# A block of a transformer with linear attention, an LSTM and an FP4 FFN: z, the additive mask and GpSimd's x1 rows at other places of the step, and two VectorE operands from PSUM to SBUF

## The chip, the cores and the metric

The kernel runs on one core of a Trainium2 chip. The metric is the device time of one execution in microseconds (us), as the median of several runs. Engines are called TensorE (PE in the profile; PEld is its weight load), VectorE (DVE), ScalarE (ACT), GpSimd (POOL) and SyncE (SP, which issues the DMAs).

## What is computed

x has 64 sequences of 64 rows of 256 values. Cut to what matters:

```python
# 1. causal attention over the word rows and one image key (16 heads of 16)
a = attention(x @ c_attn_w + b, image key and value from cond) @ c_proj_w + b
# 2. linear attention on a: q = relu(a Wq.T + bq), k = relu(a Wk.T + bk), v = a Wv.T + bv
y = (q (k.T v)) / max(q . sum(k), 1e-6) + a
x1 = x + (y - mean(y)) / sqrt(var(y) + 1e-5) * gamma + beta
# 3. an LSTM over the 64 rows, then a gated FFN on activations and weights
#    rounded to FP4 in blocks of 16
out = x1 + ffn(lstm(x1, cond))
```

## The kernel before

The kernel works in two loops. The first makes x1, the second runs the LSTM and the FFN. The change touches the first only.

**Tiles and steps.** The 4096 rows are 32 tiles of 128 rows (two sequences each). Each engine has its own program, an endless-looking `step(tiles)` that `pipeline` calls 36 times. In step n five tiles are in work: `t1` is tile n, `t2` tile n-1, up to `t5`, tile n-4. So t1 is in its projections to q, k, v and its scores; t2 in the softmax and the product with v; t3 in the normalisation of heads (o_norm) and the output projection; t4 in the linear attention, the residual sum and the statistics; t5 in the last normalisation (z, zg, x1). The order of work on each engine is the order in which `step` writes it out; engines meet only at semaphores (`wait_ge`, and `after`, which is a wait on an earlier tile that frees a buffer). Counts of a semaphore go with the tile's number.

**Precision.** Products are made in f16 with a high and a low part. For nearly every operand ScalarE copies the high part out of PSUM (`hi`), and VectorE subtracts it from the same PSUM rows and writes the low part (`lo`). For q and k the two parts stand in `qk16`, [128, 32 heads, 4 slots, 16]: ScalarE writes slot 0 (qk_hi), and for each half VectorE writes the low part (L1371) and a second copy of the high part (L1372). TensorE then transposes them.

**One step on the engines**, in the order of their programs, where the change and the prediction touch it:

- TensorE: x transposes (wait for `masked` of the tile before), linear_kv(t4), qkv(t1) (waits for `xT_lo`), outer(t4), transposes of the probabilities of t2 (wait for `p_lo`), transposes of q and k of t1 (wait for `qk_split`), linear_out(t4) (waits for `kv_masked`), transposes of o_norm, attend(t2), the transposes of the second half of the probabilities and scores(t1, 0) (wait for the kT and qT copies), project(t3), x1 transposes of t5, y transposes of t3, attend, scores(t1, 1), linear_q(t3) (waits for `yT_lo`).
- VectorE: xT_lo, the reciprocals and sums of t3 (L1346, L1350), o_norm (L1358, L1361), in the first nine steps a weight chore (rounding a weight to FP4, or a low part), the qk split, kv_bd of t4 (L1378, L1379), z of t5 (L1386), v_lo, the additive mask `add_mask` of t1 (L1398), den of t4 (L1403, waits for linear_out), the kT copy (L1408), 1/den, ctx, onT_lo, a copy of pT, masked(t1, 0), pT again, the statistics of t4 (L1432), the first maximum, mean and variance, yT_lo, masked(t1, 1), the second maximum (L1325), x1T_lo of t5.
- GpSimd: shift(t2, 1) (L604: subtract the row maximum, half the heads), probs_lo(t2, 0) and (t2, 1) (L611; wait for `p_hi`, which ScalarE makes), the image key of t1, then zg and x1 of t5 (L627, L632), x + beta of t4 (xb), the residual sum of t4 (`res_rows`), 1/sqrt of its variance (`rstd`), shift(t1, 0).
- ScalarE: exponentials of the shifted halves, p_hi, the high parts (qk_hi is L1054), the q2, k2, v2 copies, the qT copy (L1121), y_rows, yT_hi.

`add_mask` has one buffer; its sources are `mask_in`, loaded by DMA, and `causal`. `o_rec`, the reciprocals of the softmax sums, is a slice of PSUM bank 5. The scalars of z are the mean (`mean_var`) and `rstd`.

Of the kernel before, what the change touches and what calls it, by code (L numbers as in the profile page):

```python
# [31 lines left out]
S = 64  # L32
D = 256
H = 16
# [3 lines left out]
P = 128  # L38
# [60 lines left out]
def after(eng, sem, value):  # L99

    if isinstance(value, int) and value <= 0:
        return
    eng.wait_ge(sem, value)
# [82 lines left out]
def program(nc, ctx, inp, out):  # L186
# [3 lines left out]
    def sb(name, shape, dt=F32):  # L190
        return ctx.enter_context(nc.sbuf_tensor(name, shape, dt))
# [73 lines left out]
    row_max = sb("row_max", [P, H])  # L265
    p16 = sb("p16", [P, 2, H, KEYS], F16)
    pT = sb("pT", [KEYS, 2, 2, 4, P], F16)
    o_rec = bank[5][:, 512 - H:512]
    o_sum = sb("o_sum", [P, H, HD])
    o_rows = sb("o_rows", [P, H, HD])  # L270
    onT16 = sb("onT16", [P, 2, D], F16)
# [171 lines left out]
    def mask_count(t):  # L443

        c = 32 * (t.b // 2 + 1)
        return c if t.loop is None else t.loop * 32 + c
# [122 lines left out]
    def _(pool):  # L569
# [42 lines left out]

        def step(tiles):
            t1, t2, _, t4, t5 = tiles
            if t2:
                shift(t2, 1)
                probs_lo(t2, 0)
                probs_lo(t2, 1)
            if t1:

                after(pool, s["scores_ps"], t1.count(2, 2, back=1))
                pool.tensor_copy(kT[:, :, :, S:KEYS].rearrange("p h b o -> p h (b o)"),
                                 kimgT[:, :, bass.ds(t1.number() * 2, 2)]).then_inc(s["kimg_in"], 1)
            if t5:

                pool.wait_ge(s["z_ready"], t5.count())
                pool.tensor_tensor(zg_rows[:, :], z_rows[:, :], gamma_sb[:, :], ALU.mult).then_inc(s["zg_ready"], 1)  # L627
                pool.wait_ge(s["zg_ready"], t5.count())
                pool.wait_ge(s["xb_ready"], t5.count())
                after(pool, s["x1_ps"], t5.count(back=1))  # L630
                after(pool, s["x1_stored"], t5.count(per=16, nth=16, back=1))
                pool.tensor_tensor(x1_rows[:, :], zg_rows[:, :], xb_rows[:, :], ALU.add).then_inc(s["x1_ready"], 1)  # L632
            if t4:
                pool.wait_ge(xres_loaded, t4.count(per=16, nth=16))
                after(pool, s["x1_ready"], t4.count(back=1))
                pool.tensor_tensor(xb_rows[:, :], x_res[:, :], beta_sb[:, :], ALU.add).then_inc(s["xb_ready"], 1)
                if t4.loop is None and t4.b in SCALE_AT:
                    k = SCALE_AT[t4.b]
                    f, n = FP4_JOBS.index(k), N_FP4[k]
                    pool.wait_ge(s["quant_w"], Fp4.STEPS * (f + 1))  # L640
                    pool.tensor_tensor(blocks(fp4_w[k].value, n), blocks(fp4_w[k].value, n), spread(fp4_w[k].scale, n),
                                       ALU.mult).then_inc(s["scaled_w"], 1)

                pool.wait_ge(s["ctx_div"], t4.count())
                pool.wait_ge(s["y_sb"], t4.count())
                after(pool, s["z_ready"], t4.count(back=1))
                pool.tensor_tensor(res_rows[:, :], ctx_rows[:, :], y_rows[:, :], ALU.add).then_inc(s["resid"], 1)
                pool.wait_ge(s["mean_ready"], t4.count())
                pool.tensor_tensor(var_eps[:, :], mean_var[:, 1:2], eps_ln[:, :], ALU.add).then_inc(s["var_ready"], 1)
                pool.wait_ge(s["var_ready"], t4.count())  # L650
                pool.tensor_tensor(rstd[:, :], var_eps[:, :], neg_half[:, :], ALU.pow).then_inc(s["rstd_ready"], 1)
            if t1:
                shift(t1, 0)
# [540 lines left out]
    def _(dve):  # L1194
# [140 lines left out]
        def step(tiles):  # L1335
# [5 lines left out]
            if t3:  # L1341

                dve.wait_ge(s["o_copied"], t3.count())
                after(dve, s["o_norm"], t3.count(back=1))
                for h0, ps in ((0, o_ps5), (O_SLOTS, o_ps1)):
                    last = dve.reciprocal(o_rec[:, h0:h0 + ps.shape[1]], ps[:, :, 0, HD])  # L1346
                last.then_inc(s["o_sums"], 1)
                for h0, ps in ((0, o_ps5), (O_SLOTS, o_ps1)):
                    r = slice(h0, h0 + ps.shape[1])
                    last = dve.tensor_tensor(o_sum[:, r, :], ps[:, :, 0, 0:HD], o_sum[:, r, :], ALU.add)  # L1350
                last.then_inc(s["o_added"], 1)
            if t3:

                dve.wait_ge(s["o_sums"], t3.count())
                dve.wait_ge(s["o_added"], t3.count())
                after(dve, s["onT_ps"], t3.count(back=1))
                h = H // 2
                dve.tensor_tensor(o_rows[:, 0:h, :], o_sum[:, 0:h, :], o_rec[:, 0:h, None].to_broadcast([P, h, HD]), ALU.mult)  # L1358
                for e in range(2):
                    r = slice(h + 4 * e, h + 4 * e + 4)  # L1360
                    last = dve.tensor_tensor(o_rows[:, h:H, :].rearrange("p (r e) d -> p e r d", e=2)[:, e], o_sum[:, r, :],  # L1361
                                             o_rec[:, r, None].to_broadcast([P, 4, HD]), ALU.mult)
                last.then_inc(s["o_norm"], 1)
            chore(t1, 0)
            if t1:

                dve.wait_ge(s["qk_hi"], t1.count())
                heads = bank[2].rearrange("p (h d) -> p h d", d=HD)
                for h0, lo_at, hi_at in ((0, 2, 1), (H, 1, 2)):
                    r = slice(h0, h0 + H)  # L1370
                    dve.tensor_tensor(qk16[:, r, lo_at, :], heads[:, r, :], qk16[:, r, 0, :], ALU.subtract)  # L1371
                    dve.tensor_copy(qk16[:, r, hi_at, :], heads[:, r, :]).then_inc(s["qk_split"], 1)  # L1372
            if t4:

                dve.wait_ge(s["kv_ps"], t4.count())
# [4 lines left out]
                                             head_col[:, None, :].to_broadcast([P, C, P // HD]), ALU.mult)  # L1380
                last.then_inc(s["kv_masked"], 1)
                ffn_lo(t4, "outer")
            if t5:
                dve.wait_ge(s["rstd_ready"], t5.count())
                after(dve, s["zg_ready"], t5.count(back=1))
                dve.tensor_scalar(z_rows[:, :], res_rows[:, :], mean_var[:, 0:1], rstd[:, 0:1], ALU.subtract, ALU.mult)\  # L1386
                    .then_inc(s["z_ready"], 1)
            if t1:
                dve.wait_ge(s["v_hi"], t1.count())
                for b in range(2):  # L1390
# [1 line left out]
                                             bank[1][64 * b:64 * b + 64, 0:D].rearrange("p (h d) -> p h d", d=HD),  # L1392
                                             v16[0:S, t1.parity, b, 0, :, 0:HD], ALU.subtract)
                last.then_inc(s["v_lo"], 1)
            if t1:
                dve.wait_ge(mask_loaded[t1.parity], mask_count(t1))
                after(dve, s["masked"], t1.count(2, 2, back=1))
                dve.scalar_tensor_tensor(out=add_mask[:, 0:S], in0=mask_in[:, t1.parity, :], scalar=SCORE,  # L1398
                                         in1=causal[:, 0:S], op0=ALU.mult, op1=ALU.add).then_inc(s["mask_ready"], 1)
            if t4:  # L1400

                dve.wait_ge(s["ctx_ps"], t4.count())
# [39 lines left out]
                lo(t3, yT16[:, 1, :], bank[6][:, D:2 * D], yT16[:, 0, :], "yT_hi", "yT_lo")  # L1442
            if t1:
                masked(t1, 1)
            if t1:
                maxima(t1, 1)
            if t5:
# [115 lines left out]
```

## Time and profile before

| what | value |
|---|---|
| median of 3 runs | 1013.07 us (1011.14 to 1014.39) |
| profiled execution, its own time | 1014.39 us |
| its span, first to last instruction | 1012.3 us |
| TensorE busy | 877.1 us, 87% |
| VectorE busy | 801.7 us, 79% |
| ScalarE busy | 496.7 us, 49% |
| GpSimd busy | 341.3 us, 34% |
| mean granted TensorE clock | 0.964 of full |

Busy time is what an engine spent in instructions, waits left out. A share below 100% on every engine means that they wait for one another, and the chain of waits says where. In rows of the timeline the bracket gives the idle time of the engine ahead of the instruction and who ended it. Instructions of one engine overlap a little in the profile: the next one often starts 0.07 to 0.08 us ahead of the end of the one before.

### The profile page before, as it was taken

To read this page: it belongs to the slowest core of one execution; us is meant where nothing else is said; L and a number is where in the kernel's file an instruction comes from. 1 tells how busy PE (TensorE), PEld (TensorE's weight loads), DVE (VectorE), ACT (ScalarE), POOL (GpSimd) and SP (SyncE) were. 2 spreads that over 40 slices of the span, in tenths; PEclk is the share of its full clock that TensorE was granted. 3 is DMA by queue.
4 is the path that set the end of the run, shared out by engine and by line. 5 is a ranking of instruction groups with operands and counts; after the bars stand their busy time and mean duration, and the time that the engine had idled before them with its cause. 6 is when DMAs were issued, how large, how long until landed. Compare 5 with 4: busy or idle time off the path is not lost.

```text
span 1012.3 us, 27566 instructions
## 1 busy us (share of the span) xinstructions
PE 877.1 (87%) x9862; PEld 586.4 (58%) x9862; DVE 801.7 (79%) x2157; ACT 496.7 (49%) x1177; POOL 341.3 (34%) x436
## 2 busy tenths in 40 slices
PE   3378887999999999999977899999999999999984
PEld 1255565666666666666644565565665665666642
DVE  6489989778877887778763688888888888888884
ACT  2256565666676666766643333433343433333431
POOL 0124566555565555556541011111111111111111
PEclk9579999999999999999998999999999999999997
DMA  4600101011101110011100000000000000000001
GB/s 109 198 13 14 34 21 36 19 36 34 33 18 34 34 34 25 26 34 35 29 23 16 1 12 22 22 22 21 16 17 21 21 22 22 18 14 22 21 22 27
DMA packets 37143, 30.37 MB, mean 30 GB/s; under 512 B 12081, under 2 KB 35953, under 8 KB 37076
## 3 DMA queue, kind: packets, MB, share of 16 engines
q1 hardware_dynamic: 37076, 29.42, 10.4%
q8 instruction: 49, 0.80, 0.3%
q14 instruction: 18, 0.15, 0.1%
HBM read 20.87 MB, written 8.54 MB: 29 GB/s over the span
## 4 chain that ended last, share of the span: by engine, by line
PE 40%; DVE 23%; issue 14%; ACT 5%; POOL 3%; DVEq 1%; DMA 0%; POOLq 0%; ACTq 0%; SPq 0%
PE bank L711 14%; PE bank L886 8%; PE bank L987 6%; PE bank L875 6%; DVE hqT L1527 3%; PE bank L979 3%; ACT hqT L1182 2%; DVE kv_bd L1378 2%; PE bank L716 1%; ACT qk L1054 1%; DVE h_value L170 1%; DVE qk L1372 1%; DVE prob L1317 1%; DVE v L1391 1%; DVE row_max L1325 1%
## 5 line engine op out<-in xcount | busy, mean ns | idle before, releaser
L663 POOL TENSOR_TENSOR ffn_room<-h_value,h_scale 128x704 f32<-128x704 f32 x32 | 44.4, 1387 | 291.7 <-DVE h_value L171 291.7
L711 PE MATMUL bank<-gu,xqT 128*128 128x512 f16 (+1 forms) x576 | 128.2, 362 | 1.3 <-DVE xqT L1542 1.3
L611 POOL TENSOR_TENSOR p<-prob,p 128x520 f16<-128x520 f32 x64 | 79.0, 1235 | 84.6 <-ACT p L1065 84.6
L886 PE MATMUL bank<-wh,h 128*64 128x512 f16 x768 | 100.2, 385 | 3.5 <-ACT h L1157 2.1
L875 PE MATMUL bank<-wx,x1T 128*64 128x512 f16 x768 | 93.8, 379 | 0.9 <-DVE x1T L440 0.9
L987 PE MATMUL bank<-dn,hqT 128*128 128x256 f16 x576 | 70.3, 278 | 20.7 <-DVE hqT L1527 20.7
L1147 ACT ACTIVATE sig<-bank 128x256 f32<-128x256 f32 x64 | 24.9, 388 | 127.2 <-PE bank L886 126.6
L776 PE MATMUL bank<-ident,p 128*65 128x128 f16 x1024 | 75.8, 223 | 12.4 <-ACT qT L1121 10.7
L875 PEld LDWEIGHTS bank<-wx,x1T 128*64 128x64 f16 x768 | 78.7, 202 | 11.4 <-DVE x1T L440 1.2
L711 PEld LDWEIGHTS bank<-gu,xqT 128*128 128x128 f16 x576 | 53.7, 98 | 53.5 <-issue 9.9
L604 POOL TENSOR_TENSOR prob<-prob,row_max 128x520 f32<-128x520 f32 x64 | 66.6, 1058 | 32.4 <-DVE row_max L1325 32.2
L711 PE MATMUL bank<-attn,xT 128*128 128x256 f16 (+1 forms) x384 | 76.7, 342 | 0.0
L987 PEld LDWEIGHTS bank<-dn,hqT 128*128 128x128 f16 x576 | 54.5, 99 | 35.2 <-DVE hqT L1527 28.5
L1371 DVE TENSOR_TENSOR qk<-bank,qk 128x256 f16<-128x256 f32 x64 | 26.7, 417 | 59.4 <-ACT qk L1054 59.4
L776 PEld LDWEIGHTS bank<-ident,p 128*65 128x65 f16 x1024 | 61.5, 113 | 19.6 <-ACT qT L1121 12.4
L886 PEld LDWEIGHTS bank<-wh,h 128*64 128x64 f16 x768 | 35.6, 109 | 57.1 <-issue 18.6
L1527 DVE TENSOR_TENSOR hqT<-bank,hqT 128x768 f16<-128x768 f32 x32 | 30.6, 958 | 41.5 <-ACT hqT L1182 41.5
L457 ACT COPY pT<-bank 65x1024 f16<-65x1024 f16 x64 | 61.4, 1009 | 1.0 <-PE bank L776 0.2
L711 PEld LDWEIGHTS bank<-attn,xT 128*128 128x128 f16 x384 | 38.9, 101 | 32.0 <-issue 5.3
L745 PE MATMUL bank<-ident,qk 128*128 128x128 f16 x512 | 40.1, 223 | 15.2 <-DVE qk L1372 14.3
L669 POOL TENSOR_TENSOR xq<-x_value,x_scale 128x256 f32<-128x256 f32 x32 | 19.9, 622 | 98.6 <-DVE x_value L171 98.6
L1130 ACT ACTIVATE y_rows<-bank 128x256 f32<-128x256 f32 x32 | 12.3, 385 | 79.9 <-PE bank L711 64.2
(201 smaller groups left out, 2127.3 us busy)
## 6 DMA issues: line engine op xcount, KB each, us to landing
x_in<-in_x SPq DMA_DIRECT2D x32, 128.0 KB, 2.1
x_res<-in_x SPq DMA_DIRECT2D x32, 128.0 KB, 2.0
x_rows<-x_rows_sb SPq DMA_DIRECT2D x32, 128.0 KB, 1.9
ffn_room<-x_rows SPq DMA_DIRECT2D x64, 64.0 KB, 2.2
out<-ffn_room SPq DMA_DIRECT2D x64, 64.0 KB, 2.0
mask_in<-in_mask_Bx1x1xS_ff SPq DMA_DIRECT2D x64, 16.0 KB, 2.4
x1T<-in_L_cond_Wx SPq DMA_DIRECT2D x1, 1024.0 KB, 6.6
x1T<-in_L_cond_Wh SPq DMA_DIRECT2D x1, 1024.0 KB, 8.6
```

The costliest lines, as they stand in the source:

```text
L457: copy(pT[:, g % 2, :, :, :].rearrange("k a r n -> k (a r n)"), bank[3 + g % 2].bitcast(F16)[0:KEYS, :])\
L604: pool.tensor_tensor(prob[:, r, :], prob[:, r, :], row_max[:, r, None].to_broadcast([P, 8, KEYS]), ALU.subtract).then_inc(s["shifted"], 1)
L611: pool.tensor_tensor(p16[:, 1, r, :], prob[:, r, :], p16[:, 0, r, :], ALU.subtract).then_inc(s["p_lo"], 1)
L663: pool.tensor_tensor(blocks(hq, FF), blocks(fp4_h.value, FF), spread(fp4_h.scale, FF), ALU.mult).then_inc(s["hq_ready"], 1)
L711: last = pe.matmul(dst, lhs(a, c), rhs(b, c), start=first and c == 0 and a == b, stop=c == C - 1 and (a, b) == parts3[-1], skip_group_chec ...
L745: last = pe.transpose(dst.bitcast(F16)[:, P * g:P * g + P], rows[:, g0 + g, :], ident16[:, :])
L776: last = pe.transpose(dst[0:KEYS, P * (4 * part + r):P * (4 * part + r) + P], p16[:, part, 4 * g + r, :], ident16[:, :])
L875: last = pe.matmul(bank[e][B * h:B * h + B, :], x1T16[m][:, c, :, at], half_cols(wx16, a, c, h), start=False, stop=True, skip_group_check= ...
L886: last = pe.matmul(bank[e][B * h:B * h + B, :], h16[:, m, c, :], half_cols(wh16, a, c, h), start=False, stop=True, skip_group_check=True)
L979: last = pe.transpose(pair67[:, P * k:P * k + P], hq[:, P * k:P * k + P], ident[:, :])
L987: last = pe.matmul(dst, hqT16[:, a, k, :], dn16[:, m, k, :], start=k == 0 and (a, m) == parts3[0], stop=k == FFC - 1 and (a, m) == parts3[ ...
L1527: dve.tensor_tensor(hqT16[:, 1, :, :], pair67[:, 0:FFC * P].rearrange("p (k n) -> p k n", n=P), hqT16[:, 0, :, :], ALU.subtract).then_inc( ...
```

## The change

- `o_rec` becomes a tile of its own in SBUF.
- GpSimd: zg and x1 of t5 stand first in the step, ahead of shift(t2, 1).
- VectorE: `add_mask` of t1 is made behind the sums of t3, ahead of o_norm.
- VectorE: the second copy of the high part of q and k reads the f16 slot 0 of `qk16` in SBUF instead of the f32 rows in PSUM.
- VectorE: z is made in the step of the tile's statistics (as t4, between masked(t1, 1) and the second maximum) instead of in the next step behind kv_bd.

```diff
@@ -265,7 +265,7 @@
     row_max = sb("row_max", [P, H])
     p16 = sb("p16", [P, 2, H, KEYS], F16)
     pT = sb("pT", [KEYS, 2, 2, 4, P], F16)
-    o_rec = bank[5][:, 512 - H:512]
+    o_rec = sb("o_rec", [P, H])
     o_sum = sb("o_sum", [P, H, HD])
     o_rows = sb("o_rows", [P, H, HD])
     onT16 = sb("onT16", [P, 2, D], F16)
@@ -612,15 +612,6 @@
 
         def step(tiles):
             t1, t2, _, t4, t5 = tiles
-            if t2:
-                shift(t2, 1)
-                probs_lo(t2, 0)
-                probs_lo(t2, 1)
-            if t1:
-
-                after(pool, s["scores_ps"], t1.count(2, 2, back=1))
-                pool.tensor_copy(kT[:, :, :, S:KEYS].rearrange("p h b o -> p h (b o)"),
-                                 kimgT[:, :, bass.ds(t1.number() * 2, 2)]).then_inc(s["kimg_in"], 1)
             if t5:
 
                 pool.wait_ge(s["z_ready"], t5.count())
@@ -630,6 +621,15 @@
                 after(pool, s["x1_ps"], t5.count(back=1))
                 after(pool, s["x1_stored"], t5.count(per=16, nth=16, back=1))
                 pool.tensor_tensor(x1_rows[:, :], zg_rows[:, :], xb_rows[:, :], ALU.add).then_inc(s["x1_ready"], 1)
+            if t2:
+                shift(t2, 1)
+                probs_lo(t2, 0)
+                probs_lo(t2, 1)
+            if t1:
+
+                after(pool, s["scores_ps"], t1.count(2, 2, back=1))
+                pool.tensor_copy(kT[:, :, :, S:KEYS].rearrange("p h b o -> p h (b o)"),
+                                 kimgT[:, :, bass.ds(t1.number() * 2, 2)]).then_inc(s["kimg_in"], 1)
             if t4:
                 pool.wait_ge(xres_loaded, t4.count(per=16, nth=16))
                 after(pool, s["x1_ready"], t4.count(back=1))
@@ -1349,6 +1349,11 @@
                     r = slice(h0, h0 + ps.shape[1])
                     last = dve.tensor_tensor(o_sum[:, r, :], ps[:, :, 0, 0:HD], o_sum[:, r, :], ALU.add)
                 last.then_inc(s["o_added"], 1)
+            if t1:
+                dve.wait_ge(mask_loaded[t1.parity], mask_count(t1))
+                after(dve, s["masked"], t1.count(2, 2, back=1))
+                dve.scalar_tensor_tensor(out=add_mask[:, 0:S], in0=mask_in[:, t1.parity, :], scalar=SCORE,
+                                         in1=causal[:, 0:S], op0=ALU.mult, op1=ALU.add).then_inc(s["mask_ready"], 1)
             if t3:
 
                 dve.wait_ge(s["o_sums"], t3.count())
@@ -1369,7 +1374,7 @@
                 for h0, lo_at, hi_at in ((0, 2, 1), (H, 1, 2)):
                     r = slice(h0, h0 + H)
                     dve.tensor_tensor(qk16[:, r, lo_at, :], heads[:, r, :], qk16[:, r, 0, :], ALU.subtract)
-                    dve.tensor_copy(qk16[:, r, hi_at, :], heads[:, r, :]).then_inc(s["qk_split"], 1)
+                    dve.tensor_copy(qk16[:, r, hi_at, :], qk16[:, r, 0, :]).then_inc(s["qk_split"], 1)
             if t4:
 
                 dve.wait_ge(s["kv_ps"], t4.count())
@@ -1380,11 +1385,6 @@
                                              head_col[:, None, :].to_broadcast([P, C, P // HD]), ALU.mult)
                 last.then_inc(s["kv_masked"], 1)
                 ffn_lo(t4, "outer")
-            if t5:
-                dve.wait_ge(s["rstd_ready"], t5.count())
-                after(dve, s["zg_ready"], t5.count(back=1))
-                dve.tensor_scalar(z_rows[:, :], res_rows[:, :], mean_var[:, 0:1], rstd[:, 0:1], ALU.subtract, ALU.mult)\
-                    .then_inc(s["z_ready"], 1)
             if t1:
                 dve.wait_ge(s["v_hi"], t1.count())
                 for b in range(2):
@@ -1392,11 +1392,6 @@
                                              bank[1][64 * b:64 * b + 64, 0:D].rearrange("p (h d) -> p h d", d=HD),
                                              v16[0:S, t1.parity, b, 0, :, 0:HD], ALU.subtract)
                 last.then_inc(s["v_lo"], 1)
-            if t1:
-                dve.wait_ge(mask_loaded[t1.parity], mask_count(t1))
-                after(dve, s["masked"], t1.count(2, 2, back=1))
-                dve.scalar_tensor_tensor(out=add_mask[:, 0:S], in0=mask_in[:, t1.parity, :], scalar=SCORE,
-                                         in1=causal[:, 0:S], op0=ALU.mult, op1=ALU.add).then_inc(s["mask_ready"], 1)
             if t4:
 
                 dve.wait_ge(s["ctx_ps"], t4.count())
@@ -1442,6 +1437,11 @@
                 lo(t3, yT16[:, 1, :], bank[6][:, D:2 * D], yT16[:, 0, :], "yT_hi", "yT_lo")
             if t1:
                 masked(t1, 1)
+            if t4:
+                dve.wait_ge(s["rstd_ready"], t4.count())
+                after(dve, s["zg_ready"], t4.count(back=1))
+                dve.tensor_scalar(z_rows[:, :], res_rows[:, :], mean_var[:, 0:1], rstd[:, 0:1], ALU.subtract, ALU.mult)\
+                    .then_inc(s["z_ready"], 1)
             if t1:
                 maxima(t1, 1)
             if t5:
```

## Rows read from the trace of the kernel before

**Rows 1.** Stretch, us, busy of PE, PEld, DVE, ACT, POOL, PEclk, DMA

```profile
187.40:501.70 314.30, 287.73 (x4589) 208.26 (x4585) 256.63 (x838) 210.48 (x463) 180.42 (x243) 1.00 0.11 31
```

**Rows 2.** Chain that ended last, one step: start, us, what

```profile
306.74 0.84 PE bank L711 x12
309.35 0.22 PE bank L716
311.67 0.59 ACT qk L1054
320.94 0.84 PE bank L711 x12
```

**Rows 3.** Timeline, same step, first half: start, us, engine, line, operation

```profile
306.60 0.75 DVE L1317 TENSOR_TENSOR prob<-bank,add_mask 128x260 f32<-128x260 f32 x2
307.24 2.07 POOL L604 TENSOR_TENSOR prob<-prob,row_max 128x520 f32<-128x520 f32 x2
308.35 0.43 DVE L1307 TENSOR_TENSOR xT<-bank,xT 128x256 f16<-128x256 f32 x1
312.29 0.42 DVE L1371 TENSOR_TENSOR qk<-bank,qk 128x256 f16<-128x256 f32 x1 [2.31 <-ACT qk L1054]
312.86 1.18 POOL L611 TENSOR_TENSOR p<-prob,p 128x520 f16<-128x520 f32 x1 [1.92 <-ACT p L1065]
313.63 0.41 DVE L1378 TENSOR_TENSOR kv_bd<-bank,head_mask 128x256 f32<-128x256 f32 x1
```

**Rows 4.** Timeline, same step, second half

```profile
314.58 0.69 PE L842 MATMUL bank<-kv_bd,q2T 128*64 128x136 f32 x8 [0.20 <-DVE kv_bd L1379]
315.27 1.02 ACT L1121 COPY qT<-bank 128x1024 f16<-128x1024 f16 x1
315.54 0.21 DVE L1398 SCALAR_TENSOR_TENSOR add_mask<-mask_in,causal 128x64 f32<-128x64 f32 x1
315.78 0.17 DVE L1403 TENSOR_SCALAR den<-bank 128x16 f32<-128x16 f32 x1
315.87 0.68 DVE L1408 COPY kT<-bank 128x1024 f16<-128x1024 f16 x1
316.66 0.61 PE L776 MATMUL bank<-ident,p 128*65 128x128 f16 x8 [0.41 <-ACT qT L1121]
319.83 0.37 ACT L1054 CAST yT<-bank 128x256 f16<-128x256 f32 x1 [0.56 <-PE bank L804]
320.50 0.39 DVE L1307 TENSOR_TENSOR yT<-bank,yT 128x256 f16<-128x256 f32 x1
```

**Rows 5.** Instructions of the z line: ns min/median/max

```profile
L1386 DVE TENSOR_SCALAR z_rows<-res_rows,mean_var,rstd x32: 400/401/892, 101.9 to 544.6; 128x256 f32<-128x256 f32 x32
```

**Rows 6.** Timeline around the longest z instruction

```profile
511.99 1.17 POOL L611 TENSOR_TENSOR p<-prob,p 128x520 f16<-128x520 f32 x1 [1.09 <-ACT p L1065]
512.42 0.89 DVE L1386 TENSOR_SCALAR z_rows<-res_rows,mean_var,rstd 128x256 f32<-128x256 f32 x1
```

**Rows 7.** Timeline, early step: GpSimd between two VectorE instructions

```profile
48.45 2.35 DVE L1287 TENSOR_TENSOR wx<-x1T,wx 128x2048 f16<-128x2048 f32 x1
49.28 2.56 POOL L611 TENSOR_TENSOR p<-prob,p 128x520 f16<-128x520 f32 x1 [0.62 <-ACT p L1065]
50.73 2.59 DVE L167 SCALAR_TENSOR_TENSOR ffn_room<-ffn_room,w_down_inverse 128x1408 f32<-128x1408 f32 x1
```

**Rows 8.** Timeline, setup: VectorE with one SBUF source

```profile
18.09 0.28 DVE L1226 TENSOR_SCALAR kimg<-img_rows 64x256 f16<-64x256 f32 x1
```

**Rows 9.** Timeline: GpSimd's last addition to x1

```profile
301.61 0.72 POOL L632 TENSOR_TENSOR x_rows_sb<-zg_rows,xb_rows 128x256 f32<-128x256 f32 x1 [0.16 <-POOL zg_rows L627]
```

**Rows 10.** Timeline: the kT copy of two early steps

```profile
87.97 0.68 DVE L1408 COPY kT<-bank 128x1024 f16<-128x1024 f16 x1
187.41 0.68 DVE L1408 COPY kT<-bank 128x1024 f16<-128x1024 f16 x1
```

**Rows 11.** Timeline: one of the last steps

```profile
528.27 0.43 DVE L1432 BATCH_NORM_STATS2 stats<-res_rows 128x6 f32<-128x256 f32 x1 [1.31 <-POOL res_rows L647]
```

More of the change, by code:

```diff
@@ L614, in step @@
             t1, t2, _, t4, t5 = tiles
+            if t5:
+                pool.wait_ge(s["z_ready"], t5.count())
+                pool.tensor_tensor(zg_rows[:, :], z_rows[:, :], gamma_sb[:, :], ALU.mult).then_inc(s["zg_ready"], 1)
+                pool.wait_ge(s["zg_ready"], t5.count())
+                pool.wait_ge(s["xb_ready"], t5.count())
+                after(pool, s["x1_ps"], t5.count(back=1))
+                after(pool, s["x1_stored"], t5.count(per=16, nth=16, back=1))
+                pool.tensor_tensor(x1_rows[:, :], zg_rows[:, :], xb_rows[:, :], ALU.add).then_inc(s["x1_ready"], 1)
             if t2:
@@ L623, in step @@
                                  kimgT[:, :, bass.ds(t1.number() * 2, 2)]).then_inc(s["kimg_in"], 1)
-            if t5:
[L626 to L632, printed above, removed]
             if t4:
@@ L1382, in step @@
                 ffn_lo(t4, "outer")
-            if t5:
-                dve.wait_ge(s["rstd_ready"], t5.count())
-                after(dve, s["zg_ready"], t5.count(back=1))
-                dve.tensor_scalar(z_rows[:, :], res_rows[:, :], mean_var[:, 0:1], rstd[:, 0:1], ALU.subtract, ALU.mult)\
-                    .then_inc(s["z_ready"], 1)
             if t1:
```

## The prediction

> **What bounds the kernel now.** I read the stretches of the span first. The diff touches only the attention pipeline; its steady part is one stretch of 314.3 us [rows 1], and the later LSTM and FFN loop has no changed line. In that stretch TensorE is busy 92% and VectorE 82%, at full clock, so neither is saturated: look for a loop over engines. The chain that ended last shows it [rows 2]. TensorE starts linear_q at 306.74, goes through linear_kv and qkv and is ready at about 311.65; ScalarE makes qk_hi (0.59); VectorE takes over at 312.29; and its yT_lo releases the next linear_q at 320.94. The loop is 14.20 us: 4.93 TensorE, 0.6 ScalarE, 8.6 VectorE. Against the length of the stretch that is 22 steps.
>
> Three slacks in the loop matter. VectorE stands idle 2.31 us before the qk split, waiting for qk_hi [rows 3], so what runs between xT_lo and there is covered. TensorE reaches qkv at 309.35 [rows 2], while its operand xT_lo is finished at 308.78 [rows 3]: 0.57 us of cover. And VectorE's second half has almost none: yT_lo starts at 320.50, where its ScalarE operand was finished at 320.20 [rows 4].
>
> **What GpSimd does to VectorE.** The z instruction takes 400 ns, with one of 892 [rows 5]. That one began at 512.42 while GpSimd ran from 511.99 to 513.16, and ended at 513.31, 0.15 after GpSimd did [rows 6]. In the steady steps z stands where GpSimd waits for it. With two SBUF sources it goes both ways [rows 7]: GpSimd's instruction (1.17 to 1.18 elsewhere [rows 3, 6]) began at 49.28 beside VectorE's L1287, which ended at 50.80, and ended at 51.84, 1.04 later; VectorE's L167, which began at 50.73, ended at 53.32, 1.48 after that. So the two exclude each other for whole instructions, and at a release the one that waits goes first. Instructions with a PSUM source show nothing of it: kv_bd at 313.63, in the middle of GpSimd's 312.86 to 314.04, takes its plain 0.41 [rows 3]. The Trainium skill says this too (SBUF — State Buffer, "Who interferes with whom"): VectorE with two SBUF inputs or in a two-port mode, and GpSimd, hold the shared ports for a whole instruction. Here the trace agrees, by the 0.89 against 0.40.
>
> Four edits move VectorE work from PSUM operands to SBUF ones, or into a stretch where GpSimd is busy. That decides the sign.
>
> **z, moved to the end of the step.** z must wait for rstd, and GpSimd goes from rstd straight to shift(t1,0), at 307.24 [rows 3]. The half-row mask addition in front of z ends at 307.35 [rows 3]. So z always arrives behind that shift, 1.03 long (half of 2.07 [rows 3]), which ends at 308.28; z ends at 308.43 by the 0.15 of [rows 6]. Queued behind it on VectorE are the second maximum, x1T_lo and xT_lo: each is 1.0 later. xT_lo ends at 309.8 instead of 308.78, and TensorE's qkv starts at about 309.85 instead of 309.35. **+0.5 us per step on the path.** Without exclusion z costs its 0.33, below the 0.57 of cover: 0. These are the two ends; I take +0.5.
>
> **GpSimd order.** zg and x1 (0.72 each, 0.16 between [rows 9]) now stand ahead of shift(t2,1). They start when z is ready, 308.5, end at 310.13, and the shift ends at 311.17 instead of 309.3. ScalarE's exp(t2,1) then runs 311.25 to 311.9. Before, that would have delayed qk_hi (311.67) by 0.2; with qkv 0.5 later it costs nothing. If z weren't blocked, GpSimd would be 0.2 earlier, and this too would end at a tie. probs_lo(0) ends at about 312.3, which its transposes on TensorE need no earlier than 312.7.
>
> **o_rec in SBUF, and the mask ahead of o_norm.** The mask addition (0.21 [rows 4]) and three o_norm products now have two SBUF sources, and fall under shift(t2,1) and probs_lo(0). The mask waits till 311.2, the products, or two of them, till about 312.3, and they end at 312.7 instead of 309.98. The cover was 2.31, plus the 0.5 by which qk_hi is later: the split would start at 312.8. That is hidden, with 0.1 to spare. If the order at the release goes against VectorE, up to one GpSimd instruction (1.18) less 0.1 comes onto the path. I take 0.
>
> **The two hi copies from f16 in SBUF.** Now the four split instructions take 1.34, 0.335 each [rows 3]. No row has an f16 copy within SBUF. Nearest is L1226: 256 elements from SBUF in 0.28 [rows 8], against 0.41 with PSUM [rows 3]; so 0.13 less for each, 0.26 in all, with nothing and the whole 0.335 as outer bounds. But GpSimd's probs_lo(1) waits for p_hi(1), which ScalarE makes right behind qk_hi, and starts 0.57 after the first split instruction [rows 3]; the second copy would start 0.87 after it. It meets GpSimd's instruction, which ends at 1.75. kv_bd then starts at 1.8 instead of 1.34: **+0.45**, or **-0.26** if this copy doesn't share. It is one-source from SBUF like z, so I take the first. The same page of the Trainium skill counts `copy` among the operations that can take the shared pair. By its page VectorE: DVE Perf Modes ("The perf-mode tier table") a 16-bit copy goes at four elements a cycle, an estimate of 0.07 less for each than at two; a blocked copy gains nothing from that.
>
> **What leaves the second half.** z gives back 0.33 and the mask 0.24 [rows 4] ahead of den: 0.57. But den needs linear_out, which starts 0.95 after kv_bd and takes 0.69 [rows 3, 4]: with 0.07 for the release den can't come sooner than 1.71 after kv_bd starts; now it comes at 2.15. Only 0.44 counts, and the copy has taken 0.45. Net 0. If nothing is blocked, VectorE gains 0.7 to 0.8, but meets ScalarE and TensorE: the transposes at 316.66 wait for the kT copy (316.55), and ScalarE's qT copy ends at 316.29 [rows 4], so they can come 0.27 earlier; and yT_lo can come 0.22 closer to its operand. So the gain is at most 0.49.
>
> **Sum.** Steady: 22 x 0.5 = +11. In the ramp VectorE also converts weights between o_norm and the qk split; six steps took 99.4 us, 16.6 each [rows 10], so the cover of 2.31 is used up there. The o_norm that is 2.7 later counts in full, less 0.57 and 0.3 (the split now falls behind GpSimd's instruction): up to +1.8, less where ScalarE or TensorE is late; between 0 and 1.8 I take 1.3, x 6 = +8. In the last steps VectorE waited 1.31 for GpSimd's residual sum, which stood behind zg, x1 and xb [rows 11]; zg and x1 are now long done: two steps of -1, = -2. Together +17 on the profiled execution's 1014.4. That one lies 1.3 over the median of the runs; I forecast the median: 1013 + 17 = **1030 us**.
>
> **Rivals.** (A, 58%) As summed: 1030, its own range 1023 to 1038. (B, 15%) z is blocked, the copy is not: +0.5 and -0.49 cancel in the steady steps, the ramp keeps some +6, the end -2: 1017. For it: no row shows an f16 copy. (C, 13%) The other side: z isn't held back, VectorE's shorter second half is the mechanism, and it decides as soon as xT_lo ends before 309.35: -0.49 x 22 = -11, ramp -1, end -2: 999. For it: a single row shows z blocked; against it: the chain of z, rstd and shift is fixed by semaphores, and [rows 7] shows the same twice. (D, 14%) The waits pile up: o_norm misses the qk split by one GpSimd instruction, up to +1 more in each steady step: 1040 to 1052.
>
> **Numbers.** A change under 0.3% (3 us) can't be told from none here. Faster: C, 0.13. Same: the near half of B, 0.08. Slower: 0.79. The range 1010 to 1042 leaves out C and the upper half of D.
>
> **What would show it.** In the profile after: the z line near 1.1 us in the median instead of 0.40, begun beside L604; TensorE's qkv waiting for xT_lo; VectorE's idle time before the qk split near 0; every second hi copy near 1 us, the first 0.2 to 0.3; a step of 14.7. Wrong in the sign, if z stays at 0.40 and the step is below 14.2. If z is long and the step still isn't longer, the cover ahead of qkv or the gain behind den was misread.

## The result, and the profile after

The changed kernel takes **1042.53 us** (median of 4 runs, 1040.31 to 1045.4), the kernel before 1013.49 beside it: ratio **1.0292**, 95% interval 1.0256 to 1.0327. It is slower, by 29 us where 17 were forecast, and half a microsecond above the range. Its profiled span is 1040.8 us against 1012.3.

The windows of the kernel after (stretch, us, busy of PE, PEld, DVE, ACT, POOL, granted clock, DMA). I cut them at the kT copy, as [rows 10] does: six steps of ramp, 22 steady steps, and the last steps up to the LSTM loop.

```profile
87.30:204.50 117.20, 93.53 (x1248) 67.07 (x1246) 104.81 (x239) 60.29 (x127) 62.74 (x69) 0.83 0.07 20
204.50:530.70 326.20, 290.34 (x4578) 206.53 (x4577) 317.89 (x837) 213.17 (x463) 178.82 (x242) 1.00 0.10 29
530.70:576.00 45.30, 35.51 (x406) 24.24 (x404) 30.55 (x89) 19.43 (x50) 18.15 (x27) 0.85 0.08 25
```

The same for the kernel before; its steady stretch is [rows 1].

```profile
88.00:187.40 99.40, 84.63 (x1265) 59.11 (x1266) 86.86 (x239) 59.85 (x127) 58.45 (x68) 0.95 0.09 24
501.70:548.10 46.40, 33.94 (x396) 22.80 (x390) 27.63 (x89) 19.29 (x50) 19.38 (x29) 0.89 0.08 24
```

By these cuts the steady part cost +11.9 (forecast +11), the last steps -1.1 (forecast -2), and the ramp **+17.8, where +8 was forecast**. What lies before the ramp and behind the last steps differs by less than 1 us each.

One steady step of the kernel after, from its timeline: start, us, engine, line, operation. Rows 3 and 4 show such a step of before.

```profile
343.06 0.75 DVE L1317 TENSOR_TENSOR prob<-bank,add_mask 128x260 f32<-128x260 f32 x2
343.69 1.05 POOL L604 TENSOR_TENSOR prob<-prob,row_max 128x520 f32<-128x520 f32 x1
343.76 1.14 DVE L1443 TENSOR_SCALAR z_rows<-res_rows,mean_var,rstd 128x256 f32<-128x256 f32 x1
345.75 0.41 DVE L1307 TENSOR_TENSOR xT<-bank,xT 128x256 f16<-128x256 f32 x1
346.22 0.39 PE L716 MATMUL bank<-bias_rows_sb,ones_bf 96*128 96x512 bf16 x1 [0.34 <-DVE xT L1307]
346.55 1.06 POOL L604 TENSOR_TENSOR prob<-prob,row_max 128x520 f32<-128x520 f32 x1
346.63 1.06 DVE L1355 SCALAR_TENSOR_TENSOR add_mask<-mask_in,causal 128x64 f32<-128x64 f32 x1
347.57 1.18 POOL L611 TENSOR_TENSOR p<-prob,p 128x520 f16<-128x520 f32 x1
347.61 1.28 DVE L1363 TENSOR_TENSOR o_rows<-o_sum,o_rec 128x128 f32<-128x128 f32 x1
349.33 0.42 DVE L1376 TENSOR_TENSOR qk<-bank,qk 128x256 f16<-128x256 f32 x1 [0.17 <-ACT qk L1054]
349.67 0.22 DVE L1377 COPY qk<-qk 128x256 f16<-128x256 f16 x1
349.90 1.17 POOL L611 TENSOR_TENSOR p<-prob,p 128x520 f16<-128x520 f32 x1 [1.16 <-ACT p L1065]
350.14 1.02 DVE L1377 COPY qk<-qk 128x256 f16<-128x256 f16 x1
351.08 0.41 DVE L1383 TENSOR_TENSOR kv_bd<-bank,head_mask 128x256 f32<-128x256 f32 x1
352.79 0.17 DVE L1398 TENSOR_SCALAR den<-bank 128x16 f32<-128x16 f32 x1
```

Four VectorE instructions end 0.08 to 0.16 behind a GpSimd instruction that began before them: z (344.90 behind 344.74), the mask (347.69 behind 347.61), the first o_norm product (348.89 behind 348.75) and the second hi copy (351.16 behind 351.07). Their own work is 0.2 to 0.4 us; the rest of each row is a wait that the profile counts as busy. That is why VectorE rises from 801.7 to 885.0 us of busy time with the same number of instructions. TensorE now waits for xT_lo ahead of qkv (0.34), VectorE's idle time ahead of the qk split is down from 2.31 [rows 3] to 0.17, and den stands 1.71 us behind kv_bd instead of 2.15.

The two lines over all their instructions, kernel after (ns, min/median/max):

```profile
L1443 DVE TENSOR_SCALAR z_rows<-res_rows,mean_var,rstd x32: 404/1136/1139, 92.9 to 572.6; 128x256 f32<-128x256 f32 x32
L1377 DVE COPY qk<-qk x64: 209/558/2610, 40.6 to 528.0; 128x256 f16<-128x256 f16 x64
```

The z line answers to [rows 5]. The maximum of the second line, 2610 ns, fits nothing in the steady step above. It is in the ramp (kernel after, timeline):

```profile
142.20 2.80 POOL L641 TENSOR_TENSOR ffn_room<-ffn_room,w_gate_scale 128x1536 f32<-128x1536 f32 x1
142.20 0.36 DVE L1376 TENSOR_TENSOR qk<-bank,qk 128x256 f16<-128x256 f32 x1
142.47 2.61 DVE L1377 COPY qk<-qk 128x256 f16<-128x256 f16 x1
145.01 0.41 DVE L1376 TENSOR_TENSOR qk<-bank,qk 128x256 f16<-128x256 f32 x1
145.14 1.39 PE L745 MATMUL bank<-ident,qk 128*128 128x128 f16 x16 [4.45 <-DVE qk L1377]
```

GpSimd scales a block of the FFN weights here (L641), once in every second step of the ramp, 2.6 to 2.8 us long. The first hi copy, 0.21 us of work, falls behind it, and TensorE waits 4.45 us for the split. The other two scalings, at 102.20 and 181.13, stand beside copies of 2.29 and 2.51 us. The kT copies give the six steps of the ramp: 15.4, 18.2, 14.5, 17.6, 16.1 and 17.7 us before; 19.9, 19.7, 20.9, 17.4, 21.2 and 18.2 after. The first, third and fifth hold the scalings, and 16.0 of the 17.8 us are in these three. In the kernel before, the split of the third step is over 3.6 us before the scaling begins (kernel before, timeline):

```profile
133.50 0.41 DVE L1372 CAST qk<-bank 128x256 f16<-128x256 f32 x1
137.50 2.81 POOL L641 TENSOR_TENSOR ffn_room<-ffn_room,w_gate_scale 128x1536 f32<-128x1536 f32 x1
```

### The profile page after: what moved, and what is told of

Its sections match the earlier page's. It is cut to its first block and busy times, and to the rows that moved or that the text cites. A ratio compares the mean times of both kernels' runs of the same rounds, so it can differ in the third digit from the quotient of the medians.

```text
span 1040.8 us, 27556 instructions
## 1 busy us (share of the span) xinstructions
PE 892.0 (86%) x9862; PEld 595.3 (57%) x9862; DVE 885.0 (85%) x2157; ACT 500.4 (48%) x1177; POOL 343.1 (33%) x436
## 5 line engine op out<-in xcount | busy, mean ns | idle before, releaser
L776 PE MATMUL bank<-ident,p 128*65 128x128 f16 x1024 | 78.8, 228 | 1.4 <-POOL p L611 0.8
L776 PEld LDWEIGHTS bank<-ident,p 128*65 128x65 f16 x1024 | 63.9, 116 | 7.5 <-POOL p L611 1.0
L745 PEld LDWEIGHTS bank<-ident,qk 128*128 128x128 f16 x512 | 31.9, 102 | 48.4 <-DVE qk L1377 48.2
L716 PE MATMUL bank<-bias_rows_sb,ones_bf 96*128 96x256 bf16 (+1 forms) x128 | 44.3, 346 | 16.2 <-DVE xT L1307 11.2
L647 POOL TENSOR_TENSOR res_rows<-ctx_rows,y_rows 128x256 f32<-128x256 f32 x32 | 23.2, 725 | 93.8 <-DVE ctx_rows L1412 93.8
```

What stands on the lines that cost most here:

```text
L716: pe.matmul(dst, ones_bf[:, :], bias_bf[name][:, lo:hi], start=True, stop=False, skip_group_check=True)
L745: last = pe.transpose(dst.bitcast(F16)[:, P * g:P * g + P], rows[:, g0 + g, :], ident16[:, :])
L776: last = pe.transpose(dst[0:KEYS, P * (4 * part + r):P * (4 * part + r) + P], p16[:, part, 4 * g + r, :], ident16[:, :])
```

## The experiments

Eleven kernels ran beside the kernel before, which took 1011.79 us beside the first four below, 1012.47 beside changed_orec_and_scaling, mask_and_orec_alone and z_mask_scaling_first_copy, and 1012.94 beside the other four. Ratios are to these. Steps and ramps come from one profiled execution of each kernel. Those of changed_orec_in_psum and changed_copies_from_psum took 3.6 and 3.7 us less than their medians, so a ramp can't be told from another that differs by a few us. Where a text on record speaks of the ramp, it is the stretch cut above.

### The hi copies undone, and the hi copies alone

changed_copies_from_psum is the kernel after with this edit; copies_from_sbuf_alone is the kernel before with the reverse of it.

```diff
-                    dve.tensor_copy(qk16[:, r, hi_at, :], qk16[:, r, 0, :])
+                    dve.tensor_copy(qk16[:, r, hi_at, :], heads[:, r, :])
```

Expected of the first:

> The changed kernel with one edit undone: the second hi copies of q and k read PSUM again. Exclusion theory (VectorE's one-source copies within SBUF exclude GpSimd's instructions): the second copy no longer waits for probs_lo(1) (kv_bd 0.45 us earlier in a steady step), and none of them meets GpSimd's weight scaling of 2.6 to 2.8 us in the ramp. z still waits for shift(t1,0). A steady step of 14.3 to 14.4 instead of 14.83, the ramp (seven kT copies, the fourth to the tenth) near 107 us instead of 117.3, 1018 to 1022 us in all. Rival (the copies are harmless, the whole loss comes from z and the order on GpSimd): 1040 to 1047 us, as the copies from PSUM are only longer.

Expected of the second:

> The kernel before with the copy edit alone. Exclusion theory: the second copy takes about 1.0 us in the steady steps, every one behind probs_lo(1), and kv_bd and all behind it come 0.45 later, with nothing given back: a step of 14.7 instead of 14.26. GpSimd's weight scaling stands behind z here and does not meet the copies. 1022 to 1026 us. Rival (an f16 copy within SBUF does not share with GpSimd): 0.22 us each, 0.26 to 0.4 us less per step, 1004 to 1008 us.

Measured: copies from PSUM again, 1020.25 us, ratio 1.0080 (1.0053 to 1.0106); steady step 14.45, ramp 105.1. Copies from SBUF alone, 1024.49, ratio 1.0138 (1.0108 to 1.0169); step 14.77, ramp 99.3. Both totals are in the expected ranges, and the rivals' times are not reached. So on the kernel before, the copies alone cost 0.49 us a step in the mean (0.41 in most steps; two took 0.7 and 1.3 us more than the rest) and nothing in the ramp; in the changed kernel they cost 0.38 a step, 12.1 us in the ramp and 4.7 in the last steps. The second copy is long in every steady step, and nothing gives the time back while z and the mask stay in the second half (copies_from_sbuf_alone, timeline):

```profile
315.57 0.22 DVE L1372 COPY qk<-qk 128x256 f16<-128x256 f16 x1
315.81 1.17 POOL L611 TENSOR_TENSOR p<-prob,p 128x520 f16<-128x520 f32 x1 [1.93 <-ACT p L1065]
316.04 1.02 DVE L1372 COPY qk<-qk 128x256 f16<-128x256 f16 x1
316.98 0.41 DVE L1378 TENSOR_TENSOR kv_bd<-bank,head_mask 128x256 f32<-128x256 f32 x1
319.14 0.17 DVE L1403 TENSOR_SCALAR den<-bank 128x16 f32<-128x16 f32 x1
```

From kv_bd to den it is 2.16 us, as before, where the changed kernel has 1.71. An unhindered copy takes 0.22 instead of 0.41. The Trainium skill says that a 16-bit copy can run at four elements a cycle (VectorE: DVE Perf Modes, "The perf-mode tier table"); the estimate made from it, 0.07 less than the 0.28 of [rows 8], agrees with this 0.21 to 0.22. The Trainium skill also says that a copy in such a mode takes the ports shared with GpSimd (SBUF — State Buffer, "Who interferes with whom"), and the 1.02 agrees.

With the copies back in PSUM, the split of the ramp's third step runs right beside the scaling and isn't touched by it (changed_copies_from_psum, timeline):

```profile
138.71 2.80 POOL L641 TENSOR_TENSOR ffn_room<-ffn_room,w_gate_scale 128x1536 f32<-128x1536 f32 x1
138.98 0.41 DVE L1377 CAST qk<-bank 128x256 f16<-128x256 f32 x1
139.45 1.28 PE L745 MATMUL bank<-ident,qk 128*128 128x128 f16 x16 [2.25 <-DVE qk L1377]
```

### z and the GpSimd order alone; z with GpSimd waiting for it

z_and_gpsimd_order_alone is the kernel before with z moved behind masked(t1, 1), and zg and x1 ahead of shift(t2, 1), both as in the change. z_moved_shift_waits_for_z is the kernel before with z moved, GpSimd's order kept, and this wait ahead of its shift(t1, 0):

```diff
                 pool.tensor_tensor(rstd[:, :], var_eps[:, :], neg_half[:, :], ALU.pow).then_inc(s["rstd_ready"], 1)
+            if t4:
+                pool.wait_ge(s["z_ready"], t4.count())
             if t1:
```

Expected of the first:

> The kernel before with z moved to the end of the step and GpSimd's zg and x1 ahead of shift(t2,1); copies, mask and o_rec as before. Exclusion theory: z 1.1 us in the steady steps, qkv 0.5 us later, 0.33 given back in the second half: a step of 14.4 to 14.5 and 1015 to 1020 us. Rival (z is not held back by GpSimd; it costs its 0.33 under cover and leaves the second half): a step of 13.9, 1004 to 1007 us.

Expected of the second:

> The kernel before with z moved to the end of the step, GpSimd's order as before, and one wait added on GpSimd: shift(t1,0) starts after z. Exclusion theory: z is back at 0.40 us, xT_lo comes only 0.33 us later, which TensorE's cover of 0.57 hides, and the second half is 0.33 shorter: a step of 13.9, 1003 to 1008 us. Rival (the length of z and the lateness of xT_lo have to do with the place of z, not with GpSimd's instruction): z stays near 1.1 us and with shift(t1,0) 0.6 us later the step is 14.5 or more, over 1018 us.

Measured: the first 1016.52 us, ratio 1.0049 (1.0026 to 1.0072), step 14.54, ramp 98.7; z takes 1136 ns in the median. The second 1003.93, ratio **0.9924** (0.9907 to 0.9941); z takes 412 ns, 415 at most. What the blocked z costs is seen at TensorE: from the start of linear_q to that of qkv it takes 2.51 us in the kernel before (median of the steady steps), 3.06 in the first kernel and 2.49 in the second. The two also differ in GpSimd's order, so their totals alone don't show it.

The second kernel's total lies in the expected range, but by luck: its step is 14.45, longer than before, and not the 13.9 expected. Its gain is in the ramp (92.1 against 99.4) and the last steps (40.4 against 46.4), where its granted clock is 1.00. The steady step shows what was missed (z_moved_shift_waits_for_z, timeline):

```profile
315.20 0.41 DVE L1445 TENSOR_SCALAR z_rows<-res_rows,mean_var,rstd 128x256 f32<-128x256 f32 x1
315.77 2.07 POOL L604 TENSOR_TENSOR prob<-prob,row_max 128x520 f32<-128x520 f32 x2 [0.61 <-DVE z_rows L1445]
322.98 0.72 POOL L632 TENSOR_TENSOR x_rows_sb<-zg_rows,xb_rows 128x256 f32<-128x256 f32 x1 [0.16 <-POOL zg_rows L627]
323.18 0.60 DVE L1395 SCALAR_TENSOR_TENSOR add_mask<-mask_in,causal 128x64 f32<-128x64 f32 x1
```

z is free, but the mask addition ahead of den has fallen beside GpSimd's addition to x1: 0.60 instead of 0.21 [rows 4], and den comes 2.23 us behind kv_bd instead of 2.15. The expectation had moved z and left out what else then meets.

### The ramp: o_rec back in PSUM, the scaling moved, and both

changed_orec_in_psum is the kernel after with the first of these edits, changed_scaling_behind_residual with the second, which puts GpSimd's residual sum ahead of the scaling (L641), so that the scaling comes later; changed_orec_and_scaling has both.

```diff
-    o_rec = sb("o_rec", [P, H])
+    o_rec = bank[5][:, 512 - H:512]
...
                 pool.tensor_tensor(xb_rows[:, :], x_res[:, :], beta_sb[:, :], ALU.add).then_inc(s["xb_ready"], 1)
+                pool.wait_ge(s["ctx_div"], t4.count())
+                pool.wait_ge(s["y_sb"], t4.count())
+                after(pool, s["z_ready"], t4.count(back=1))
+                pool.tensor_tensor(res_rows[:, :], ctx_rows[:, :], y_rows[:, :], ALU.add).then_inc(s["resid"], 1)
                 if t4.loop is None and t4.b in SCALE_AT:
...
-                pool.wait_ge(s["ctx_div"], t4.count())
-                pool.wait_ge(s["y_sb"], t4.count())
-                after(pool, s["z_ready"], t4.count(back=1))
-                pool.tensor_tensor(res_rows[:, :], ctx_rows[:, :], y_rows[:, :], ALU.add).then_inc(s["resid"], 1)
```

Expected of changed_orec_in_psum:

> The changed kernel with o_rec back in PSUM bank 5; the mask addition stays ahead of o_norm. My theory: the o_norm products, 1.27 us for the first in the changed kernel because it stands behind probs_lo(0), are back at 0.29, but in the steady steps VectorE only waits longer for qk_hi: a step of 14.8 as in the changed kernel. In the ramp the weight chores start up to 1.0 us earlier: 2 to 5 us there. 1037 to 1041 us. Rival (o_norm is on the path in the steady steps, since VectorE reaches the qk split with only 0.17 us to spare): a step shorter by 0.2 us or more, under 1036 us.

Expected of changed_scaling_behind_residual:

> The changed kernel with GpSimd's three weight scalings (L641) moved behind the residual sum of the same step, where GpSimd otherwise waits 2.6 us or more for the mean and VectorE works on PSUM operands. Collision theory (the second half of the ramp's loss is hi copies of 2.3 to 2.6 us that stand behind a weight scaling, and the TensorE clock that falls while TensorE waits): no hi copy over 1.1 us, the three steps of 19.9 to 21.2 us come down by 2 us or more each, the ramp (fourth to tenth kT copy) 106 to 111 us instead of 117.3, the steady step unchanged at 14.8, 1031 to 1036 us in all. Rival (the ramp is long because o_norm and the chores come later on VectorE, whatever GpSimd scales): the ramp changes by less than 3 us.

Expected of changed_orec_and_scaling:

> The changed kernel with both: o_rec back in PSUM and the weight scalings behind the residual sum. Alone they took 12 and 9 us off its ramp of 117.3 us (105.4 and 108.1). Theory A (o_norm's delay is what pushes the hi copies back onto the scaling, so both edits cure the same collision, and each leaves a different part of the other delays): the ramp 98 to 103 us, and no hi copy over 1.1 us. Theory B (two independent losses that add): a ramp of 96 us or less. Theory C (one and the same loss): 105 us. The steady step stays at 14.8, so 1018 to 1027 us in all.

Measured: 1027.35 us (1.0149, 1.0126 to 1.0173), 1033.07 (1.0209, 1.0180 to 1.0239) and 1026.04 (1.0136, 1.0119 to 1.0153). All three keep a steady step of 14.83, so what they give back lies outside it: in the ramp, and with o_rec in PSUM also in the last steps (40.7 us at a granted clock of 1.00, where the kernel after has 45.3 at 0.85). The windows of the ramp, one for each kernel in this order:

```profile
85.40:190.80 105.40, 87.07 (x1248) 61.87 (x1246) 96.98 (x240) 60.58 (x127) 60.79 (x69) 0.90 0.08 24
```

```profile
86.80:194.90 108.10, 88.61 (x1248) 63.58 (x1246) 98.93 (x240) 60.61 (x127) 63.02 (x69) 0.89 0.08 22
```

```profile
85.50:188.00 102.50, 85.98 (x1248) 61.13 (x1246) 94.73 (x240) 60.60 (x127) 60.84 (x69) 0.92 0.08 24
```

Against the 117.2 of after: -11.8, -9.1 and -14.7. The scaling alone did about what was expected: no copy is over 1.02 us any more, and the three steps come down by 2.2, 2.8 and 1.9 us. The third step of the ramp reads (changed_scaling_behind_residual, timeline)

```profile
139.76 0.36 DVE L1376 TENSOR_TENSOR qk<-bank,qk 128x256 f16<-128x256 f32 x1
140.04 0.21 DVE L1377 COPY qk<-qk 128x256 f16<-128x256 f16 x1
140.31 1.08 PE L745 MATMUL bank<-ident,qk 128*128 128x128 f16 x16 [2.05 <-DVE qk L1377]
144.57 2.81 POOL L645 TENSOR_TENSOR ffn_room<-ffn_room,w_gate_scale 128x1536 f32<-128x1536 f32 x1
```

Moving the scaling also lets the residual sum come earlier, which could have been the gain. With the copies from PSUM the residual sum still stands behind the scaling, and the same three steps come down by 2.0, 2.6 and 2.1 us. So about 7 us in these steps are the collision of copy and scaling, as two different edits both show. The 2.2 us that the moved scaling gives in the other three steps of the ramp are not explained by it.

o_rec missed: 1037 to 1041 was expected, for a ramp at most a few us shorter, and it gave more than the scaling. The rival's total came out, but not its mechanism: the steady step stays, with VectorE idle 1.19 us instead of 0.21 before the split (medians). With o_norm reading PSUM again, VectorE comes to the split earlier, and the copies mostly get past before the scaling begins. In the third step the split begins at 134.07, 1.43 ahead of the scaling, where in the kernel after both begin at 142.20 (changed_orec_in_psum, timeline)

```profile
135.06 0.57 DVE L1377 COPY qk<-qk 128x256 f16<-128x256 f16 x1
135.50 2.81 POOL L641 TENSOR_TENSOR ffn_room<-ffn_room,w_gate_scale 128x1536 f32<-128x1536 f32 x1
```

One long copy is left (2.50 us, beside the scaling at 168.62). Two edits worth 11.8 and 9.1 alone give 14.7 together, not 20.9: that is what is to be seen if both avoid the same collision (theory A; the longest copy is 1.02). In whole times the scaling adds nothing clear of noise once o_rec is in PSUM: 1026.04 against 1027.35.

### The mask and o_rec alone

mask_and_orec_alone is the kernel before with these two edits of the change (the mask addition leaves its old place behind v_lo, which isn't shown):

```diff
-    o_rec = bank[5][:, 512 - H:512]
+    o_rec = sb("o_rec", [P, H])
...
                 last.then_inc(s["o_added"], 1)
+            if t1:
+                dve.wait_ge(mask_loaded[t1.parity], mask_count(t1))
+                after(dve, s["masked"], t1.count(2, 2, back=1))
+                dve.scalar_tensor_tensor(out=add_mask[:, 0:S], in0=mask_in[:, t1.parity, :], scalar=SCORE,
+                                         in1=causal[:, 0:S], op0=ALU.mult, op1=ALU.add).then_inc(s["mask_ready"], 1)
             if t3:
```

Expected:

> The kernel before with the mask addition ahead of o_norm and o_rec in SBUF, nothing else. Theory: both fall into VectorE's idle time ahead of the qk split, where they wait for GpSimd at no cost in the steady steps, and the mask leaves the stretch ahead of den: a step of 14.0 to 14.1 instead of 14.28. In the ramp that idle time is used up and o_norm's wait behind probs_lo(0) counts: 2 to 5 us more. 1009 to 1013 us in all. Rival (a two-source instruction costs the steady steps too): a step of 14.28 or more, over 1014 us.

Measured: 1010.21 us, ratio 0.9985 (0.9975 to 0.9995), step 14.13 instead of 14.29, ramp 98.9, where a longer one was expected. Where GpSimd keeps its order, the mask falls between its shifts and probs_lo(0), and an o_norm product that is held is covered (VectorE has 1.41 us left before the split): the mask takes 215 ns in the median, 285 at most. The edit is a small gain by itself. In the changed kernel, with its new order on GpSimd, shift(t2,1) and probs_lo(0) stand beside the mask and the product, and both are held (1.06 and 1.28 us above).

### A better version

z_shift_waits_mask_early is z_moved_shift_waits_for_z with the mask addition ahead of o_norm; z_mask_and_scaling moves the scaling behind the residual sum too; z_mask_scaling_first_copy also takes the first hi copy from SBUF, by this edit. o_rec and the other copies stay in PSUM.

```diff
-                    dve.tensor_copy(qk16[:, r, hi_at, :], heads[:, r, :])
+                    dve.tensor_copy(qk16[:, r, hi_at, :], heads[:, r, :] if h0 else qk16[:, r, 0, :])
```

Expected of z_shift_waits_mask_early:

> The kernel with z moved and shift(t1,0) waiting for z, and now the mask addition ahead of o_norm as well; o_rec and copies in PSUM. In the run without the mask edit the mask addition took 0.60 instead of 0.21 beside GpSimd's x1 addition, and den came no earlier, which ate what z had left free. Theory: out of that place it frees 0.6 us ahead of den, of which 0.44 counts before den waits for linear_out: a step of 13.8 to 14.0 instead of 14.45, 991 to 997 us. Rival (the later shift(t1,0), and with it exp(t2,1) ahead of qk_hi, is what holds that kernel at 14.45): no change by the mask, 1002 to 1006 us.

Expected of z_mask_and_scaling:

> The same with GpSimd's weight scalings behind the residual sum. Theory: in three steps of the ramp the residual sum, and the statistics that VectorE makes of it in order ahead of yT_lo, stop waiting for a scaling of 2.6 to 2.8 us: 1 to 1.4 us in each, so 3 to 4 us below the run without this edit, 988 to 994 us, if the scaling is over before rstd is due. Rival (the scaling, now 2.8 us in a gap of about 2.6, delays rstd, z and shift(t1,0) by as much as it frees): within 1 us of that run.

Expected of z_mask_scaling_first_copy:

> The fastest version so far (z moved, shift(t1,0) waits for it, mask early, scalings behind the residual sum) with the first of the two hi copies read from f16 in SBUF; it ends before GpSimd's probs_lo(1) begins. Theory: 0.22 instead of 0.41 for that copy, everything behind it 0.1 to 0.2 us earlier, but VectorE is no longer what the step waits for (its kT copy and yT_lo come behind ScalarE's qT copy and yT_hi): a step of 13.8 to 13.94, 995 to 999 us. Rival (this copy collides too, as a one-source copy within SBUF does elsewhere): a step of 14.1 or more and copies of 0.5 to 1 us.

Measured: 1001.93 us, ratio 0.9881 (0.9844 to 0.9918); **998.51, ratio 0.9863** (0.9841 to 0.9885), the lowest median here; and 1000.89, ratio 0.9877 (0.9850 to 0.9905). The step of the first is 13.94, as expected; its total missed the expected 991 to 997; the ramp of its profiled execution took 99.3 us at a granted clock of 0.91, where z_moved_shift_waits_for_z had 92.1 at 1.00. The second is 3.4 us below the first, as expected, but missed its 988 to 994, and that difference isn't clear of noise: two executions of the first took 994.68 and 995.52, and the ramps (99.3 and 94.2) differ mostly in TensorE's busy time (86.1 and 81.4) at granted clocks of 0.91 and 0.96. The third missed its 995 to 999. kv_bd follows the start of the split after 1.14 us instead of 1.34, but the stretch from den to the next linear_q is 0.18 longer, so the step is 13.92 against 13.94. The windows of z_mask_and_scaling, cut as above:

```profile
87.30:181.50 94.20, 81.45 (x1248) 58.64 (x1247) 89.59 (x240) 59.61 (x127) 60.21 (x68) 0.96 0.09 26
181.50:488.10 306.60, 289.24 (x4578) 208.30 (x4576) 260.85 (x837) 207.96 (x463) 179.46 (x243) 1.00 0.11 31
488.10:531.00 42.90, 33.13 (x406) 23.00 (x404) 26.94 (x88) 19.64 (x50) 19.14 (x29) 0.92 0.08 26
```

TensorE is busy 289 us of the steady stretch, as against 288 in [rows 1]; what went is its waiting, 26.6 us down to 17.4.

## Why the prediction was right in sign and short in size

**z behind the shift, +0.5 a step.** Held. z takes 1.14, TensorE waits for xT_lo, and qkv starts 0.52 us later behind linear_q (3.03 instead of 2.51, medians). The cover was a little smaller than the 0.57 of the prediction: the timeline has qkv's first product at 309.19, and xT_lo ends at 308.78.

```profile
309.19 0.38 PE L716 MATMUL bank<-bias_rows_sb,ones_bf 96*128 96x512 bf16 x1
```

With z and the order alone the step grows by only 0.26, because z has left the second half (kv_bd to den is 1.83 there). Blocking as the cause is shown by the wait that takes it away: z 0.41, and qkv back at 2.49.

**The hi copies: +0.45, given back by den's 0.44.** Held in both halves. The second copy is 1.02, and kv_bd starts 1.75 behind the split instead of 1.34, +0.41; in the changed kernel den comes at 1.71 behind kv_bd, the bound that was worked out. The first copy is 0.22 in the steady steps.

**GpSimd order, mask and o_norm at nothing in steady steps.** Held, and tight: 0.17 us of idle time are left before the split. With o_rec back in PSUM there are 1.19, and the step stays at 14.83. The whole came to +0.54 a step where +0.5 was forecast.

**The ramp, "1.3, x 6 = +8".** This term failed: +17.8, above even the bound of 1.8 a step. It was made of o_norm being late in steps without cover, and counted each step alike. The steps aren't alike. Three hold a GpSimd instruction of 2.6 to 2.8 us, and in the kernel before it stood later than the split, behind z, zg, x1 and xb. Moving zg and x1 ahead of p_lo moved the scaling forward too, to the very time at which the change puts two SBUF copies. The prediction followed zg and x1 through the steady step, and priced the copies against p_lo(1) alone; it didn't ask what else in GpSimd's queue comes earlier. With the scaling out of the way the ramp costs +8.7 instead of +17.8; about 7 of these 9.1 us are in the three steps of the collision. Neither part costs that by itself: the copies alone leave the ramp at 99.3, z and the order alone at 98.7. The term that was summed, o_norm being late, was not too small: o_rec back in PSUM gives 5.6 us, below its +8, where the scaling is already moved (108.1 to 102.5). The collision was the part put at nothing, without being looked at.

**The last steps, -2.** They measured -1.1; over the kernels here this stretch takes 40.4 to 46.4 us, the short ones at a granted clock of 1.00, so the term is neither confirmed nor refuted by one profile.

**The rivals.** B is refuted by the copy of 1.02, C by z's 1.14; C's mechanism is real, though, and worth 0.35 us a step once GpSimd waits for z and the mask is early. D's range, 1040 to 1052, holds the measured time, but it was reached by an o_norm that misses the split in every steady step, and it doesn't miss it there.

**What stays open.** In the ramp TensorE's busy time rose by 8.9 us (84.6 to 93.5) and its idle time by 8.9 (14.8 to 23.7), while its granted clock went from 0.95 to 0.83. Part of the excess is therefore the same work at the lower clock. How the 17.8 us divide between the waits themselves and the clock was not separated; no kernel here holds one and changes the other. Nor does the collision end TensorE's waits for the split: with the scaling moved it still waits 3.2, 3.7, 2.1 and 3.9 us in four steps of the ramp, where the longest before is 1.6.

## What to carry to other kernels

Before an operand is moved from PSUM to SBUF, or a VectorE instruction to another place, list what GpSimd runs at that time, and price the instruction at the rest of GpSimd's instruction, not at its own duration. When an order is changed in one engine's queue, look at every later instruction of that queue in every stage, the rare long ones above all: here three instructions that occur once in two steps of the ramp were worth about 7 of the 29 us, in their own steps alone. Where a short instruction and a long one are released by the same event and exclude each other, let the long one wait for the short one: here it cost GpSimd a wait of 0.61 us, and TensorE's qkv started as early as before. Then look at what the short one's new place moves: the steady step became shorter than before only when the mask addition had moved too.

## What the runs showed of the hardware that was not expected

An f16 copy of 128x256 within SBUF takes 0.21 us alone, half of the 0.41 from the f32 rows in PSUM, and up to 2.61 beside GpSimd: the faster form is the one that can be held back. From PSUM, at the same place beside a GpSimd instruction of 2.80 us, it takes 0.41.

TensorE's granted clock fell after a long wait. Behind the wait of 4.45 us in the ramp of the kernel after, it is 0.50 from 146 to 152 us, the lower level, 1.2 GHz, and the block of eight products ahead of den takes 1.18 us; in the steady steps it takes 0.69 [rows 4] at a granted clock of 1.00:

```profile
146.46 1.18 PE L842 MATMUL bank<-kv_bd,q2T 128*64 128x136 f32 x8
```

Over the ramp the longest times come with the lowest clock: 117.2 us at 0.83, 108.1 at 0.89, 105.4 at 0.90, then 94.1 at 0.96 and 92.1 at 1.00. The order isn't strict (99.3 us stand at 0.91 in z_shift_waits_mask_early and at 0.97 in copies_from_sbuf_alone), and which is cause and which effect the runs don't show.
